# Row sums from a column of ones in the combine product, and dispatch exponentials left in PSUM

**Profiler page.** The page is one execution under the profiler, slowest core; times in us unless marked ns, Lnnn a source line. Parts: engine busy times, 40 slices in busy tenths (PEclk is TensorE's granted clock), DMA queues, the critical chain, the costliest instruction groups (busy, mean ns, idle before and its releaser), DMA issues.

```text
span 1012.6 us, 24454 instructions
## 1 busy us (share of the span) xinstructions
PE 926.7 (92%) x8853; PEld 837.5 (83%) x8853; DVE 774.9 (77%) x2107; ACT 781.3 (77%) x1390; POOL 388.5 (38%) x501
## 2 busy tenths in 40 slices
PE   4979999999999999999875899999999999999997
PEld 3778898889888888988764788888888888888886
DVE  6878777877877787778445788888888888888863
ACT  6758888888888888888543688888888888888885
POOL 4764324433442343233313444433344433344300
PEclk9979999999999999999978899999999999999999
DMA  8202223323111111012593022212122212122212
GB/s 205 57 22 51 60 64 83 78 56 73 41 41 30 32 41 41 21 41 43 118 270 94 22 49 53 52 36 48 45 52 52 52 37 48 45 52 52 52 43 47
DMA packets 188995, 60.74 MB, mean 60 GB/s; under 512 B 137504, under 2 KB 188832, under 8 KB 188960
## 3 DMA queue, kind: packets, MB, share of 16 engines
q1 hardware_dynamic: 188528, 60.14, 25.0%
q10 hardware_dynamic: 432, 0.13, 0.1%
HBM read 22.31 MB, written 4.39 MB: 26 GB/s over the span
## 4 chain that ended last, share of the span: by engine, by line
PE 44%; ACT 24%; DVE 13%; issue 11%; POOL 1%; DVEq 0%; ACTq 0%; POOLq 0%
ACT L645 7%; ACT E_c L645 6%; ACT E_dh L652 5%; PE bankH L317 4%; PE bankH L319 4%; DVE procl L886 4%; PE bankH L1164 4%; PE bankH L318 4%; ACT proch L656 3%; DVE E_dl L891 3%; PE bankM L1066 3%; PE bankM L995 3%; PE bankT L1046 3%; PE bankM L1001 1%; ACT mT L680 1%
## 5 line engine op out<-in xcount | busy, mean ns | idle before, releaser
L1204 PE MATMUL bankH<-w2s,hT 128*128 128x128 f32 x2048 | 275.4, 278 | 0.0
L1204 PEld LDWEIGHTS bankH<-w2s,hT 128*128 128x128 f32 x2048 | 248.3, 192 | 0.4
L523 POOL TENSOR_TENSOR scale_x<-floor_var,mhalf 128x2 f32<-128x2 f32 x64 | 45.1, 704 | 463.8 <-DVE floor_var L903 463.7
L886 DVE TENSOR_TENSOR procl<-bankH,proch 128x512 f16<-128x512 f32 x64 | 44.3, 692 | 167.5 <-ACT proch L656 167.4
L638 ACT ACTIVATE hT<-bankH 128x512 f32<-128x512 f32 x192 | 114.9, 598 | 47.3 <-PE bankH L319 34.8
L670 ACT ACTIVATE slots_n<-bankH,rslot 128x128 f32<-128x128 f32 x128 | 40.1, 364 | 74.1 <-DVE rslot L932 74.1
L516 POOL TENSOR_TENSOR xc<-x,nmean 128x256 f32 (+1 forms) x64 | 92.3, 1443 | 12.9 <-POOL mix_scale L556 6.2
L645 ACT ACTIVATE E_c<-bankL,nrowmax 128x512 f32<-128x512 f32 x128 | 86.8, 683 | 6.6 <-DVE nrowmax L820 5.9
L943 DVE SCALAR_TENSOR_TENSOR E_cl<-E_c,E_ch 128x1024 f16<-128x1024 f32 x64 | 91.5, 1429 | 0.1
L1164 PE MATMUL bankH<-xnh,E_dh 128*128 128x129 f16 x512 | 66.8, 227 | 22.6 <-DVE procl L886 18.9
L317 PE MATMUL bankH<-sTh,w1h 128*128 128x512 f32 x192 | 80.7, 420 | 4.1 <-DVE sTl L946 3.8
(11 more groups left out here) (344 smaller groups left out, 2657.1 us busy)
## 6 DMA issues: line engine op xcount, KB each, us to landing
toep_early<-resp_dram SPq DMA_DIRECT2D x20, 512.0 KB, 4.7
toep_late<-resp_dram SPq DMA_DIRECT2D x12, 512.0 KB, 7.0
x<-in_L_attn_x SPq DMA_DIRECT2D x8, 512.0 KB, 7.2
out_x<-x SPq DMA_DIRECT2D x32, 128.0 KB, 2.1
E_cTh<-E_ch SPq DMA_TRANSPOSE x64, 2.7
E_cTl<-E_cl SPq DMA_TRANSPOSE x64, 2.8
raw_w<-in_L_ffn_w SPq DMA_DIRECT2D x2, 256.0 KB, 6.0
raw_se<-in_L_ffn_slot_embeds SPq DMA_DIRECT2D x1, 256.0 KB, 6.0
```

Of the source, the lines that this page charges most:

```text
L1204: e = pe.matmul(bankH[:, 1, s * D:(s + 1) * D], hT[:, k, s * P:(s + 1) * P], w2s[:, k, :], start=(k == 0 and s == 0), stop=(k == HT - 1), ...
```

**Timings so far.**

- median of 3 runs: 1012.12 us (1010.56 to 1012.25)
- the profiled execution: 1014.4 us, span 1012.6 us
- TensorE matmul busy: 926.7 us (92%)
- ScalarE busy: 781.3 us (77%)
- VectorE busy: 774.9 us (77%)
- GpSimd busy: 388.5 us (38%)
- mean granted TensorE clock: 0.975 of full speed

**Reference program.**

```python
logits = jnp.einsum('bsd,etd->bset', xn, se)
dispatch = jax.nn.softmax(logits, axis=1)
slots = jnp.einsum('bsd,bset->betd', xn, dispatch)
h = jax.nn.gelu(slots @ w1, approximate=False)
processed = h @ w2
combine = jax.nn.softmax(logits.reshape(b, s, e * t), axis=-1)
out = jnp.einsum('bnd,bsn->bsd', processed.reshape(b, e * t, d), combine)
...
x = x + 0.5 * ffn(layernorm(x))
x = x + mixer(layernorm(x))
x = x + 0.5 * ffn(layernorm(x))
```

**Modification.** proch gets a 129th column of ones in each of its four blocks, and the high-part matmuls of the combine product are one column wider, so that their last column is the row sum of the (scaled) combine weights. The accumulator of the E_c exponential goes. VectorE takes reciprocal and factor from the product's last column after the product. The exact dispatch exponentials are written back in place into bankL instead of into the buffer E_d, and E_dl reads them there. Some buffers change their place in SBUF.

```diff
-        rowsum = sb("rowsum", [P, 2, TT], F32)
+        proch = sb("proch", [P, ST, D + 1], F16)
...
-        E_d = sb("E_d", [P, TT, SLOTS], F32, ffn)
...
+        out_bank = bankM[:, 1, 0:TT * SC].rearrange("p (t c) -> p t c", c=SC)
...
-                    act.activation(E_c[:, t, :], bankL[:, t, :], ACT.Exp, bias=nrowmax[:, t:t + 1],
-                                   accum_out=rowsum[:, nxt, t:t + 1]).then_inc(Ec_s[t], 1)
+                    act.activation(E_c[:, t, :], bankL[:, t, :], ACT.Exp, bias=nrowmax[:, t:t + 1])\
+                       .then_inc(Ec_s[t], 1)
...
-                    act.activation(proch[:, :, :].rearrange("p s d -> p (s d)"), bankH[:, 1, :], ACT.Copy)\
+                    act.activation(proch[:, :, 0:D], bankH[:, 1, :].rearrange("p (s d) -> p s d", d=D), ACT.Copy)\
...
-                        act.activation(E_d[:, t, :], bankL[:, t, :], ACT.Exp).then_inc(Ed_s[t], 1)
+                        act.activation(bankL[:, t, :], bankL[:, t, :], ACT.Exp).then_inc(Ed_s[t], 1)
...
-                    dve.tensor_tensor(procl[:, :, :].rearrange("p s d -> p (s d)"), bankH[:, 1, :],
-                                      proch[:, :, :].rearrange("p s d -> p (s d)"), ALU.subtract).then_inc(proc_s, 1)
+                    dve.tensor_tensor(procl[:, :, :], bankH[:, 1, :].rearrange("p (s d) -> p s d", d=D),
+                                      proch[:, :, 0:D], ALU.subtract).then_inc(proc_s, 1)
...
-                        e = dve.tensor_tensor(E_dl[:, t, :], E_d[:, t, :], E_dh[:, t, :], ALU.subtract)
+                        e = dve.tensor_tensor(E_dl[:, t, :], bankL[:, t, :], E_dh[:, t, :], ALU.subtract)
...
-                    dve.wait_ge(Ec_s[TT - 1], i + (base + 2))
-                    dve.reciprocal(rrow[:, :], rowsum[:, nxt, :]).then_inc(rrow_s, 1)
...
-                if has(1):
-                    dve.wait_ge(rrow_s, i + (base + 2))
-                    dve.tensor_scalar(hrrow[:, nxt, :], rrow[:, :], cscale[:, 0:1], None, ALU.mult).then_inc(hrrow_s, 1)
...
                 if has(0):
+                    dve.wait_ge(out_ps, i + (base + 1))
+                    dve.reciprocal(rrow[:, :], out_bank[:, :, D]).then_inc(rrow_s, 1)
+                    dve.wait_ge(rrow_s, i + (base + 1))
+                    dve.tensor_scalar(hrrow[:, :], rrow[:, :], cscale[:, 0:1], None, ALU.mult).then_inc(hrrow_s, 1)
                     dve.wait_ge(hrrow_s, i + (base + 1))
-                    dve.wait_ge(out_ps, i + (base + 1))
...
-                        pe.matmul(bankM[:, 1, t * D:(t + 1) * D], m[:, par, t, s, :], proch[:, s, :],
-                                  start=(s == 0 and n == 0), stop=False)
+                        pe.matmul(out_bank[:, t, 0:D + 1], m[:, par, t, s, :], proch[:, s, :],
+                                  start=(s == 0 and n == 0), stop=False, skip_group_check=True)
```

More of the change, by code:

```diff
@@ L137, in macaron_kernel @@
         xnh = sb("xnh", [P, 2, TT, D + 1], F16)
-        xnl = sb("xnl", [P, 2, TT, D], F16)
         E_ch = sb("E_ch", [P, TT, SLOTS], F16)
@@ L147, in macaron_kernel @@
         nrowmax = sb("nrowmax", [P, TT], F32)
-        rowsum = sb("rowsum", [P, 2, TT], F32)
+        proch = sb("proch", [P, ST, D + 1], F16)
         rrow = sb("rrow", [P, TT], F32)
-        hrrow = sb("hrrow", [P, 2, TT], F32)
+        hrrow = sb("hrrow", [P, TT], F32)
         rslot = sb("rslot", [P, 2, 2], F32)
         ffn = ExitStack()
-        E_d = sb("E_d", [P, TT, SLOTS], F32, ffn)
         E_dh = sb("E_dh", [P, TT, SLOTS], F16, ffn)
         E_dl = sb("E_dl", [P, TT, SLOTS], F16, ffn)
+        xTh = sb("xTh", [P, 2, SEQ], F32R, ffn)
+        xTl = sb("xTl", [P, 2, SEQ], F32R, ffn)
         hT = sb("hT", [P, HT, SLOTS], F32, ffn)
@@ L165, in macaron_kernel @@
         slots_n = sb("slots_n", [P, ST, D], F32, ffn)
-        xTh = sb("xTh", [P, 2, SEQ], F32R, ffn)
-        xTl = sb("xTl", [P, 2, SEQ], F32R, ffn)
-        proch = sb("proch", [P, ST, D], F16, ffn)
         procl = sb("procl", [P, ST, D], F16, ffn)
+        xnl = sb("xnl", [P, 2, TT, D], F16, ffn)
         ffn.close()
@@ L727, in _ @@
                 dve.memset(xnh[:, h, :, D:D + 1], 1.0)
+            dve.memset(proch[:, :, D:D + 1], 1.0)
             dve.memset(ones[:, :], 1.0).then_inc(ones_s, 1)
@@ L815, in w2_scale @@
                 link(dve.reciprocal(bscale[:, :], rb[:, :]))
-                link(dve.tensor_scalar(cscale[:, :], bscale[:, :], 0.5 / HALF, None, ALU.mult))
+                link(dve.tensor_scalar(cscale[:, :], bscale[:, :], 0.5, None, ALU.mult))
             def negate_rowmax(base, i):
@@ L968, in ffn_body @@
                 if has(0):
+                    dve.wait_ge(out_ps, i + (base + 1))
+                    dve.reciprocal(rrow[:, :], out_bank[:, :, D]).then_inc(rrow_s, 1)
+                    dve.wait_ge(rrow_s, i + (base + 1))
+                    dve.tensor_scalar(hrrow[:, :], rrow[:, :], cscale[:, 0:1], None, ALU.mult).then_inc(hrrow_s, 1)
                     dve.wait_ge(hrrow_s, i + (base + 1))
-                    dve.wait_ge(out_ps, i + (base + 1))
                     for t in range(TT):
                         n = i * TT + t
-                        e = dve.scalar_tensor_tensor(out=tile(n), in0=bankM[:, 1, t * D:(t + 1) * D].unsqueeze(1),
-                                                     scalar=hrrow[:, par, t:t + 1], in1=tile(n),
+                        e = dve.scalar_tensor_tensor(out=tile(n), in0=out_bank[:, t, 0:D].unsqueeze(1),
+                                                     scalar=hrrow[:, t:t + 1], in1=tile(n),
                                                      op0=ALU.mult, op1=ALU.add)
@@ L994, in combine_hi @@
                     for n, m in enumerate((E_cTh, E_cTl)):
-                        pe.matmul(bankM[:, 1, t * D:(t + 1) * D], m[:, par, t, s, :], proch[:, s, :],
-                                  start=(s == 0 and n == 0), stop=False)
+                        pe.matmul(out_bank[:, t, 0:D + 1], m[:, par, t, s, :], proch[:, s, :],
+                                  start=(s == 0 and n == 0), stop=False, skip_group_check=True)
             def combine_lo(par, t):
                 for s in range(ST):
-                    e = pe.matmul(bankM[:, 1, t * D:(t + 1) * D], E_cTh[:, par, t, s, :],
-                                  procl[:, s, :], start=False, stop=(s == ST - 1))
+                    e = pe.matmul(out_bank[:, t, 0:D], E_cTh[:, par, t, s, :],
+                                  procl[:, s, :], start=False, stop=(s == ST - 1), skip_group_check=True)
                 return e
```

**Outcome.** Change in run time: +1.9%.

The kernel became slower: 1031.92 us median (1029.9 to 1034.1, 4 runs) against 1012.18 us of the kernel before in the same comparison, ratio 1.0191 with a 95% interval of 1.0154 to 1.0228. The profiled execution has a span of 1028.1 us at a mean granted clock of 0.976 of full speed (1012.6 us and 0.975 before), so the clock is not the cause.

The account below looks back on a forecast made before the run. The prediction took TensorE to set the step in both feed-forward stages. Costs of 0.8 + 1.2 + 0.4 = 2.4 us, less about 1 us, gave 1012.1 + 1.4 = 1013.5 us, range 1007.5 to 1017.5.

Parts of the forecast that it names:

- where it waits for proch anyway: VectorE, behind the combine product: moved reciprocal of the row sums costs some 0.4 us only at each of two stages' ends.
- the moved work is small: VectorE's reciprocal of the row sums, moved behind the combine product: some 0.4 us at each stage's end, covered elsewhere.
- TensorE, and not ScalarE, releases proch: Second feed-forward stage: proch starts 0.04 us after the last project matmuls end; ScalarE has some 0.07 us to spare.
- the saved accumulator reads become slack: ScalarE: two reads of 0.19 us a step go, about 0.3 us with pitch, nearly all becoming slack ahead of proch.
- reading the exponentials from PSUM adds 0.02 us a step: VectorE's two E_dl subtractions, priced from procl's 692 ns against 683: 0.02 us a step, 1.2 us over 64 steps.
- the rows of 129 some hundredths: ScalarE's proch write and VectorE's procl read: some hundredths each; 0.4 us in all, including the product's extra column.
- about 1 us comes back at the stages' starts: Starts of the feed-forward stages: the shorter exponentials do count there, taking about 1 us off the time.
- The strongest way to slower: Line from proch through VectorE: split rows and PSUM reads cost 0.08 us a step, 5 us, 1017 us; slower: chance 0.34.

**Why the prediction was wrong.**

The main cause: in the second feed-forward stage the two small instructions that make the combine factor (a reciprocal and a scaling) now stand directly ahead of the update of x on VectorE's list, and the scaling takes 0.68 us there, because it meets GpSimd's instruction for xnh (the float16 part of the normalised rows xn). So x is done later than TensorE needs it, and TensorE stands still 0.56 to 0.62 us in most steps before transposes that write to the PSUM bank from which x is updated. With these two instructions moved back up the list, and everything else of the change kept, the kernel took 1012.71 us, as the kernel before.

- That VectorE pays for the move "where it waits for proch anyway", and so only at the ends of the stages (0.8 us in all): this step failed. VectorE did wait some 2 us a step for proch, but that wait is itself set by TensorE, and TensorE's run to proch begins with transposes that wait for x. The margin was not the idle time ahead of procl but the 0.4 us between the end of x and the transposes. VectorE's list up to x grew by 0.95 us. What the margin did not cover kept the transposes waiting in 27 steps of the stage, 14.8 us in all. The late x also makes the row maximum and the combine exponentials late, and behind these, in every other step, TensorE's subtraction of the column maximum by another 0.16 us, some 2 us in all. Together that is about 17 us; in the profiled executions the second stage grew by 17.3 us, and the medians differ by 1031.92 - 1012.18 = 19.7 us. In the first stage, where the steps take 14.6 us, the move did cost nothing, so for that half the step held.
- That the moved work is small: mis-sized. The scaling of 128x2 elements takes 0.24 us on average in the first stage's middle but 0.65 us in the second's, since there it meets GpSimd's xnh: in the step shown it ended at 702.81 us of the execution, xnh at 702.79. The trace of the kernel before had it at 0.57 to 0.58 us in the same stage already, ending 0.02 us behind another GpSimd instruction, against 0.22 us in the stage's last steps. What the long scaling costs shows inside the profile after: in two steps it took 0.23 us, TensorE waited 0.15 us there before the transposes, and the steps took 13.9 us where other steps of the same kind took 14.35 to 14.38 us. With the factor made in the other order, so that a reciprocal and not a scaling meets xnh, it took 0.17 us, and the kernel 1020.32 us. The Trainium skill, page "SBUF — State Buffer", section "SBUF: two separate sides", states that VectorE in a 2-port mode and GpSimd share a pair of ports that one of them holds for a whole instruction while the other is blocked; the common end of the two instructions agrees with that.
- That TensorE, and not ScalarE, releases proch, so that the saved accumulator reads become slack: right. proch follows the project matmuls by 0.04 us before and 0.03 us after, and with the factor back in its old place the kernel without accumulator is at 13.79 us a step against 13.81 us, no clear gain. (The prediction took ScalarE's instruction ahead of proch, which ends at 814.85, for the exact exponentials; it is the float16 ones, E_dh. The argument stands all the same.) The reads do count once VectorE sets the step, at some 0.18 us a step and not the 0.3 us put on them: with the factor moved down in the kernel before, which keeps them, a step took 14.21 us, and in the change with the factor made in the other order, which lacks them and has the transposes as late, 14.03 us.
- That reading the exponentials from PSUM adds 0.02 us a step, and the rows of 129 some hundredths: not so. The subtraction took 681 ns against 683, procl 692 ns both times, and with the exponentials in place alone the kernel took 1012.07 us (ratio 0.9984, 0.9968 to 0.9999). The wider product and the split rows cost nothing either: they are in the kernel that took 1012.71 us.
- That about 1 us comes back at the stages' starts: no run shows it. The change with the factor back in its old place, without the reads, had a ratio of 0.9982, and the kernel before with only the exponentials in place, with the reads, 0.9984.
- The strongest way to slower named in the prediction was the PSUM reads and split rows, 1017 us. It was the wrong mechanism; the move that did it had been put down as nearly free.

**What to carry to other kernels.**

An engine's idle time before one instruction is not a margin for everything on its list: when work is moved, look for the first instruction behind its new place that another engine waits for, and take the margin there, also where that wait is for a buffer to come free and not for data. Two small dependent instructions directly ahead of their user cost their full length and the wait between them and the user, while the same two placed some instructions earlier, between others that do not need them, cost nothing here. And a tiny instruction can be long where it meets another engine: price it by the row at its new neighbours, not by its size.

**What the runs showed of the hardware.**

The scaling and GpSimd's xnh are close to a tie, and a few nanoseconds decide it. In three kernels (the change, the change with E_d back in its buffer, the kernel before with only the factor moved) the record of the scaling starts 43 to 54 ns ahead of that of xnh in most steps of the second stage. In all 36 of these steps with a lead of 46 ns or less it took 682 to 686 ns and ended 0.02 us behind xnh; in all 26 with 50 ns or more it took 228 to 230 ns, and xnh 0.65 to 0.66 us instead of 0.62; at 47 ns it was long in 12 steps and short in 4. So an earlier start in the records is not enough to go first, and the same place on the list can cost 0.45 us a step or nothing. The lead of 50 ns or more is found only in the kernel with only the factor moved; why it is longer there was not tested.

ScalarE's exponential that writes back into PSUM took 579 ns against 599 ns into SBUF.
